# Joining and padding the loads of the weight tails in a two-block transformer kernel

### Which function is being tuned?

```python
# block 0
h = modulate(layer_norm(x, ln1_w, ln1_b), sh_msa, sc_msa)
x = x + g_msa * attention(h, wq, wk, wv, wo, wo_b)          # 16 heads of 9
h = modulate(layer_norm(x, ln2_w, ln2_b), sh_mlp, sc_mlp)
x = x + g_mlp * (gelu(h @ fc1_w + fc1_b) @ fc2_w + fc2_b)   # hidden 576
# block 1
qkv = modulate(ln(x), sh_msa, sc_msa) @ w_qkv + b_qkv
x = x + g_msa * (attention(qkv) @ w_proj + b_proj)
xn = modulate(ln(x), sh_mlp, sc_mlp)
cw = top-2-of-4 gate weights from xn @ w_gate
hmid = gelu(einsum('tc,ech->eth', xn, w1) + b1)
out = x + g_mlp * einsum('te,etc->tc', cw, einsum('eth,ehc->etc', hmid, w2) + b2)
```

### What does the change do?

Each set of tail loads into `w_tail` becomes one transfer of 32 rows per group; the host lays out the groups' copies, with zeros in rows 17 to 31. Four other loads are padded with zero rows: `ada_gt` from 17 to 32, `wo_m` from 108 to 112, `wo_t` from 37 to 48, and the last block of `w2_0` from 65 to 80. The instructions that read them keep their old rows, and the waits for the tails count one transfer. The order of issue stays.

```diff
--- before.py
+++ after.py
@@ -67,6 +67,7 @@
 LOGIT_BANK, UP1_BANK = 0, 3
 GD = (NHG - 1) * GW
 GL = GW + 1
+R0P, GDP, GLP = [-(-r // 16) * 16 for r in (R0 + 1, GD, GL)]
 
 
 
@@ -146,8 +147,8 @@
         ada_c1 = w1_m[:, HIDP:HIDP + 3 * NMOD * (D + 1)].rearrange("p (n f) -> p n f", n=3 * NMOD)
         w2_0 = sb("w2_0", [P, NM0, D])
         w2_1 = sb("w2_1", [P, NM1, D])
-        wo_m = sb("wo_m", [GD, 2, D])
-        wo_t = sb("wo_t", [GL, 2, D])
+        wo_m = sb("wo_m", [GDP, 2, D])
+        wo_t = sb("wo_t", [GLP, 2, D])
         b2_row = sb("b2_row", [P, E, D])
         gates = sb("gates", [P, 4, D])
         NC_ = (P, 8, 8, E, E, D)
@@ -339,8 +340,7 @@
         @block.sync
         def _(sp):
             def tails_in(lo, hi, groups, name):
-                for g in range(groups):
-                    sp.dma_start(w_tail[RG * g:RG * g + KT_, lo:hi], w_tails[:, lo:hi]).then_inc(s[name], 16)
+                sp.dma_start(w_tail[0:RG * groups, lo:hi], w_tails[0:RG * groups, lo:hi]).then_inc(s[name], 16)
 
             sp.dma_start(cst[:, :], consts).then_inc(s["consts_in"], 16)
             sp.dma_start(X[:, :, :].rearrange("p t d -> p (t d)"), x).then_inc(s["x_in"], 16)
@@ -348,11 +348,11 @@
             sp.dma_start(wq_m[:, 0, :], wqkv[:, 0, :]).then_inc(s["wq_in"], 16)
             tails_in(W_QKV[0], W_QKV[1], TU, "wt0_in")
             sp.dma_start(ada_g, ada_gates[0:P, :]).then_inc(s["adag_in"], 16)
-            sp.dma_start(ada_gt[0:KT_, :], ada_gates[P:D + 1, :]).then_inc(s["adag_in"], 16)
+            sp.dma_start(ada_gt[0:RG, :], ada_gates[P:P + RG, :]).then_inc(s["adag_in"], 16)
             sp.dma_start(wo_m[:, :, :], wo).then_inc(s["wo_in"], 16)
             sp.dma_start(wo_t[:, :, :], wo_tails).then_inc(s["wo_in"], 16)
             sp.dma_start(w2_0[:, 0:NM0 - 1, :], w2_a).then_inc(s["w2_in"], 16)
-            sp.dma_start(w2_0[0:R0 + 1, NM0 - 1, :], w2_last).then_inc(s["w2_in"], 16)
+            sp.dma_start(w2_0[0:R0P, NM0 - 1, :], w2_last).then_inc(s["w2_in"], 16)
             sp.dma_start(ada_c1, ada_cols[:, NMOD:, :]).then_inc(s["ada1_in"], 16)
             tails_in(W_FC1, W_GATE, 3, "wf_in")
             sp.dma_start(w1_m[:, 0:HIDP], w1[:, 0:HIDP]).then_inc(s["w1_in"], 16)
@@ -415,7 +415,7 @@
                 if i < 4:
                     w, m = (wo_m, wo_t)[i % 2], i // 2
                     r = (GD, GL)[i % 2]
-                    pool.tensor_tensor(w[:, m, :], w[:, m, :], gates[0:r, 2 * m, :], ALU.mult).then_inc(s["gated"], 1)
+                    pool.tensor_tensor(w[0:r, m, :], w[0:r, m, :], gates[0:r, 2 * m, :], ALU.mult).then_inc(s["gated"], 1)
                 elif i < GATED0 - 1:
                     m = 2 * (i - 4)
                     pool.tensor_tensor(w2_0[:, m:m + 2, :], w2_0[:, m:m + 2, :],
@@ -1058,7 +1058,7 @@
             transpose_main(0, 1)
             transpose_tails(0, 1)
             pe.wait_ge(s["wq_in"], 16)
-            pe.wait_ge(s["wt0_in"], 16 * TU)
+            pe.wait_ge(s["wt0_in"], 16)
             for u in range(U):
                 project_main(0, u)
                 project_tails(0, u)
@@ -1172,14 +1172,14 @@
                     pe.wait_ge(s["oTt_ev"], 1)
                 for j in range(TU):
                     t = u * TU + j
-                    mm(ps[:, PROJ_BANK[u], j * SU:j * SU + D], oT[:, t * P:(t + 1) * P], wo_m[:, 0, :], start=(j == 0), stop=False,
+                    mm(ps[:, PROJ_BANK[u], j * SU:j * SU + D], oT[:, t * P:(t + 1) * P], wo_m[0:GD, 0, :], start=(j == 0), stop=False,
                        skip_group_check=True)
 
             def project_last_heads0(u):
                 pe.wait_ge(s["oTt_ev"], u + 1)
                 for j in range(TU):
                     t = u * TU + j
-                    last = mm(ps[:, PROJ_BANK[u], j * SU:j * SU + D], oTt[0:GL, t * P:(t + 1) * P], wo_t[:, 0, :], start=False, stop=True,
+                    last = mm(ps[:, PROJ_BANK[u], j * SU:j * SU + D], oTt[0:GL, t * P:(t + 1) * P], wo_t[0:GL, 0, :], start=False, stop=True,
                               skip_group_check=True)
                 last.then_inc(s["proj_mm"], 1)
 
@@ -1276,7 +1276,7 @@
             project_first_heads0(1)
             project_last_heads0(1)
             up_main(0, range(1, NM0))
-            pe.wait_ge(s["wf_in"], 48)
+            pe.wait_ge(s["wf_in"], 16)
             up_tails(0, (0, 2, 4, 1, 3))
             keep_warm(4, 3)
             transpose_main(1, 1)
@@ -1291,7 +1291,7 @@
             down(2)
             down(3)
             pe.wait_ge(s["wq1_in"], 16)
-            pe.wait_ge(s["wt1_in"], 16 * TU)
+            pe.wait_ge(s["wt1_in"], 16)
             transpose_main(2, 0)
             transpose_tails(2, 0)
             keep_warm(7, 2)
@@ -1407,9 +1407,9 @@
             pe.transpose(ps[0:GW, OTT_BANK[1][0], 0:P], o_tok[:, 0, GD:D], idf[:, :]).then_inc(s["heads_tr"], 1)
             keep_warm(2, 1)
             pe.wait_ge(s["oT_ev"], U + 1)
-            mm(ps[:, PROJ_BANK[U], 0:D], oT[:, 0:P], wo_m[:, 1, :], start=True, stop=False)
+            mm(ps[:, PROJ_BANK[U], 0:D], oT[:, 0:P], wo_m[0:GD, 1, :], start=True, stop=False)
             pe.wait_ge(s["oTt_ev"], U + 1)
-            mm(ps[:, PROJ_BANK[U], 0:D], oTt[0:GL, 0:P], wo_t[:, 1, :], start=False, stop=True).then_inc(s["proj_mm"], 1)
+            mm(ps[:, PROJ_BANK[U], 0:D], oTt[0:GL, 0:P], wo_t[0:GL, 1, :], start=False, stop=True).then_inc(s["proj_mm"], 1)
 
             def up_tile(m, main):
                 to = ps[:, UP1_BANK + m // 4, P * (m % 4):P * (m % 4 + 1)]
@@ -1421,7 +1421,7 @@
                        start=False, stop=True, tile_position=(g, 0), skip_group_check=True).then_inc(s["up_mm"], 1)
 
             pe.wait_ge(s["we_in"], 16)
-            pe.wait_ge(s["wg_in"], 16 * NGR)
+            pe.wait_ge(s["wg_in"], 16)
             keep_warm(5, 8)
             transpose_main(3, 0)
             transpose_tails(3, 0)
@@ -1478,7 +1478,10 @@
         for lo in (0, 3):
             parts = [w[:, m * D:(m + 1) * D].T for m in (lo, lo + 1)]
             ada_cols += [c[0:P] for c in parts] + [grouped(tail(c, np.zeros((1, D + 1), np.float32))) for c in parts]
-    ada_gates = np.concatenate([w[:, m * D:(m + 1) * D] for w in ada_wb for m in (2, 5)], axis=1)
+    def padded(w, rows):
+        return np.concatenate([w, np.zeros((rows - len(w),) + w.shape[1:], np.float32)])
+
+    ada_gates = padded(np.concatenate([w[:, m * D:(m + 1) * D] for w in ada_wb for m in (2, 5)], axis=1), P + RG)
 
     one, none = np.ones(D, np.float32), np.zeros(D, np.float32)
     ln_w = [f[L0 + "ln1_w"], f[L0 + "ln2_w"], one, one]
@@ -1498,12 +1501,12 @@
     wo_b = [f[L0 + "wo_b"], f[L1 + "b_proj"]]
     shared = {
         "ada_cols": np.stack(ada_cols, axis=1), "ada_gates": ada_gates, "wqkv": np.stack([w[0:P] for w in wqkv], axis=1),
-        "w_tails": np.concatenate([tail(w, r[None]) for w, r in tails], axis=1),
-        "wo": np.stack([w[0:GD] for w in wo], axis=1),
-        "wo_tails": np.stack([np.concatenate([w[GD:D], r[None]]) for w, r in zip(wo, wo_b)], axis=1),
+        "w_tails": grouped(np.concatenate([tail(w, r[None]) for w, r in tails], axis=1)),
+        "wo": padded(np.stack([w[0:GD] for w in wo], axis=1), GDP),
+        "wo_tails": padded(np.stack([np.concatenate([w[GD:D], r[None]]) for w, r in zip(wo, wo_b)], axis=1), GLP),
         "w1": w1[0:P],
         "w2_a": f[L0 + "fc2_w"][0:(NM0 - 1) * P].reshape(NM0 - 1, P, D).transpose(1, 0, 2),
-        "w2_last": np.concatenate([f[L0 + "fc2_w"][(NM0 - 1) * P:], f[L0 + "fc2_b"][None]]),
+        "w2_last": padded(np.concatenate([f[L0 + "fc2_w"][(NM0 - 1) * P:], f[L0 + "fc2_b"][None]]), R0P),
         "w2_e": f[L1 + "w2"].reshape(NM1, P, D).transpose(1, 0, 2),
         "b2": f[L1 + "b2"].reshape(1, -1),
     }
```

### What does the profiler show before the change?

One profiled execution on the slowest core, in us unless ns is written; L12 is line 12 of the kernel. 1 busy time (PEld: TensorE's weight loads), 2 busy tenths in 40 slices (PEclk: granted clock), 3 DMA queues, 4 the chain that ended last, 5 costly groups with the idle time before them and its releaser, 6 DMA issues.

```text
span 147.3 us, 4059 instructions; the slowest of 8 cores (145.3 to 147.3 us)
## 1 busy us (share of the span) xinstructions
PE 129.2 (88%) x1173; PEld 72.2 (49%) x1173; DVE 96.3 (65%) x254; ACT 81.0 (55%) x172; POOL 57.4 (39%) x173
## 2 busy tenths in 40 slices
PE   5879989698999998787989999989878999869993
PEld 1345643253333333343444767944336576329882
DVE  0674689789798998989454537575868852234521
ACT  4434884336978888659684041256777969110410
POOL 7580678714573222223400688167166220032000
PEclk9999999959999999999999999999999999999999
DMA  4988121100101111001078000360000000000000
GB/s 121 200 193 272 57 85 44 31 18 16 24 18 31 22 27 33 18 18 28 14 250 186 36 28 28 105 240 30 28 13 2 4 0 7 0 2 4 0 0 20
DMA packets 7465, 8.30 MB, mean 56 GB/s; under 512 B 5366, under 2 KB 6156, under 8 KB 7120
## 3 DMA queue, kind: packets, MB, share of 16 engines
q1 hardware_dynamic: 7444, 8.04, 20.0%
HBM read 6.92 MB, written 0.07 MB: 47 GB/s over the span
## 4 chain that ended last, share of the span: by engine, by line
PE 57%; DVE 16%; issue 12%; DMA 7%; POOL 3%; ACT 2%; DVEq 1%; SPq 1%; POOLq 0%; ACTq 0%
PE ps L1143 8%; PE ps L1121 5%; DVE nmx L833 5%; PE ps L1100 4%; PE ps L1454 4%; DMA arena<-in_ada_cols 4%; PE ps L988 3%; DMA qmT<-qk 3%; PE ps L1417 3%; PE ps L1351 3%; PE ps L1364 3%; PE ps L1013 3%; PE ps L1086 2%; PE ps L1200 2%; PE ps L1321 2%
## 5 line engine op out<-in xcount | busy, mean ns | idle before, releaser
L615 ACT ACTIVATE arena<-ps 128x512 f32<-128x512 f32 x64 | 34.7, 595 | 14.1 <-PE ps L1121 12.3
L833 DVE TENSOR_REDUCE nmx<-ps 128x2 f32<-128x1024 f32 x32 | 38.1, 1219 | 3.4 <-PE ps L1100 2.9
L988 PE MATMUL ps<-warm 128*128 128x512 bf16 x75 | 23.0, 414 | 2.6 <-DVE warm L764 1.6
L1143 PE MATMUL ps<-arena,vS 128*32 128x256 f32 x256 | 17.5, 385 | 1.5 <-DVE o_tok L801 0.6
L440 POOL CAST qk<-nmx 128x2 bf16<-128x2 f32 x32 | 6.1, 192 | 24.4 <-DVE nmx L833 24.0
L1121 PE MATMUL ps<-qmT,kqT 64*128 64x256 bf16 x128 | 13.0, 276 | 2.8 <-DMA qmT<-qk 1.4
L1100 PE MATMUL ps<-kqT 64*128 64x512 bf16 x64 | 13.0, 398 | 0.7 <-DVE kqT L791 0.5
L988 PEld LDWEIGHTS ps<-warm 128*128 128x128 bf16 x75 | 7.3, 106 | 11.3 <-issue 8.3
L389 POOL TENSOR_TENSOR rstd<-ve,minus_half 128x2 f32<-128x2 f32 (+1 forms) x7 | 5.0, 714 | 16.8 <-DVE ve L712 16.8
L1143 PEld LDWEIGHTS ps<-arena,vS 128*32 128x32 f32 x256 | 6.8, 109 | 7.9 <-issue 5.7
L553 ACT ACTIVATE hT<-ps,ab_b,ab_a 128x256 f32<-128x256 f32 (+1 forms) x6 | 3.3, 545 | 13.5 <-PE ps L995 9.7
(11 more groups left out here) (193 smaller groups left out, 237.9 us busy)
## 6 DMA issues: line engine op xcount, KB each, us to landing
w<-in_w_e SPq DMA_DIRECT2D x1, 1296.0 KB, 9.5
w_m<-in_w SPq DMA_DIRECT2D x1, 1152.0 KB, 16.9
w_m<-in_ada_cols SPq DMA_DIRECT2D x1, 870.0 KB, 9.6
w_tail<-in_w_tails SPq DMA_DIRECT2D x4, 153.3 KB
qmT<-qk SPq DMA_TRANSPOSE x32, 2.3
wq_m<-in_wqkv SPq DMA_DIRECT2D x2, 216.0 KB, 8.4
w_m<-in_w SPq DMA_DIRECT2D x1, 320.0 KB, 13.2
arena<-in_ada_cols SPq DMA_DIRECT2D x1, 290.0 KB, 5.2
```

The source lines that it names most:

```text
L615: act.activation(prob0[:, g % NPROB, 2 * (n % 2) + hh, 2 * cp:2 * cp + 2, :].rearrange("p c q -> p (c q)"), ps[:, EX_BANK + v % NEX, :], A ...
L833: v.tensor_reduce(nmx[:, k, :], ps[:, b:b + 2, :], AX.X, ALU.max, negate=True).then_inc(a0["m_max"], 1)
L988: mm(ps[:, bank, :], warm[:, 0:P], warm[:, :], start=True, stop=True)
L1143: last = mm(ps[RG * h:RG * (h + 1), PV_BANK[g], 0:SU], vS[:, hg, c, h, :], prob0[:, g % NPROB, h, c, :], start=(c == 0), stop=(c == T - 1) ...
```

### How long did it take before?

| what | value |
| --- | --- |
| time, median of 3 runs | 149.29 us (148.85 to 149.47) |
| the profiled execution | 148.91 us, slowest core's span 147.3 us |
| spans of the 8 cores | 145.3 to 147.3 us |
| busy, slowest core | TensorE 88%, VectorE 65%, ScalarE 55%, GpSimd 39% |
| queue of all loads | 7444 packets, 8.04 MB |
| read from memory | 6.92 MB |
| tail loads into `w_tail` | x4 of 153.3 KB, x3 of 42.5 KB, x4 of 28.7 KB |

### What was predicted before the run?

Bound from 3 to 28 us by weights arriving, then the first transposing query transfers. Core ends near 145.3 us, 0.4 more for the slowest (145.7), plus 1.6 from span to time: 147.3 us, 8 in 10 between 146.0 and 149.1.

### Did it help?

New time over old: 1.0124, so slower.

The kernel with the change takes 150.98 us (median of 4 runs, 150.05 to 151.44), the one before 149.16 us in the same comparison (148.85 to 149.47): a ratio of 1.0124, 95% interval 1.0084 to 1.0164. It became slower, where faster was forecast. The medians here are of all executions, while the ratios, intervals and counts leave out slowed ones (a whole die slowed, or over 1.5% above the fastest of the same kernel).

A forecast was written before the change was run, and what follows sets the result against it.

The forecast's parts named there:

- The late tails are needed only near 129 us and have room.: Late tail loads: spreading them over all engines was taken as safe, since they are needed only near 129 us.
- The other side, 150.3 us.: Zeros and copies lengthen early loads, clock falls elsewhere: keeps 2 us, adds about 1; slower by over 0.5% given 0.07.
- 17-row loads sit in one engine's queue.: Core 2, 16 to 18 us: DMA share 0.06 read as 17-row loads in one engine's queue, behind evenly spread loads.
- The long landing of a transfer of queries falls to about 2.3 us, TensorE's wait of 1.4 us for it goes, and the clock dip with it.: Core 2, early: transposing transfer lands in about 2.3 us, not 5.8; TensorE's 1.4 us wait and clock dip until 34 go.
- Cores 2, 6 and 7 would then end like core 0: Ends of cores: these three would finish near core 0's 145.3 us; core 2 had ended at 147.3.

### Why was the prediction wrong?

The main cause of the measured outcome, 150.98 us against 149.16: the last set of tail loads, issued right behind the load of the experts' output biases, was spread over all DMA engines, and with it there that load landed later (up to 11.4 us after its issue, up to 9.7 before). GpSimd waits for those biases (line 428) before it takes the reciprocal root of the second normalisation (line 389), and on four of the eight cores of the profiled execution it came late. With the last set put back to four transfers of 17 rows the kernel took 148.95 us against 149.28; with the last set alone changed, 151.12 against 149.28; with the whole change, but GpSimd's two products with the biases and one with the experts' second weights moved behind the reciprocal root, 148.27 against 149.06 (ratio 0.9942, 0.9912 to 0.9971).

- **"The late tails are needed only near 129 us and have room."** This step failed. It asked when the tails are needed, not whom they disturb. The 17-row loads trickled through one engine (on core 3 a DMA share of 0.07 between 80 and 90 us); spread, they take most of a share of 0.42 there, and the biases land later, by a way that stays open (below). Before the change GpSimd's wait at line 389 was only 0.17 to 2.26 us, depending on the core, and on two cores nothing of it was to spare, as its product and the step of VectorE that the root waits for ended together. On core 3 the 1.53 us were used up, the reciprocal root came 1.94 us later, and the next one 3.47 us later, with the granted clock at 0.86 between 80 and 90 us.
- **The other side, 150.3 us.** The prediction gave it for early loads lengthened by zeros and copies, and a clock that falls elsewhere. That the measured 150.98 lies near it is luck as to the loads: with only the early loads lengthened and spread the kernel took 148.95 against 149.28. Nor are zeros needed in the late set: with each late transfer cut to 16 rows plus one row, so that this set loads no zero, the kernel still took 151.07 us against 149.06. A clock did fall elsewhere, on cores 3 and 6 behind the late reciprocal root.
- **17-row loads sit in one engine's queue.** This held. Between 16 and 18 us the DMA share of core 2 was 0.06, one engine of sixteen; after, it is 0.38 there and 0.01 in the next 2 us (0.45 before), so the loads are over by 18 us. The Trainium skill, page "DMA: Bandwidth & Descriptors", section "Why a DMA increments its semaphore by 16 and not by 1", says that a copy goes to the largest number of engines up to 16 that divides the slowest dimension of its source and of its destination, so 17 rows get one and 32 get sixteen. The trace agrees, and so does the run with four late transfers of 32 rows (151.64 us), which behaves like the joined one.
- **The long landing of a transfer of queries falls to about 2.3 us, TensorE's wait of 1.4 us for it goes, and the clock dip with it.** Half right. On core 2 the longest such landing fell only from 5.8 to 4.5 us, but it no longer held TensorE, and the clock stayed at 1.00 where it had been 0.78 and 0.69. On core 2 the stretch from the first to the last row maximum of block 0's attention shrank from 47.9 us (19.8 to 67.7) to 46.0 us (19.9 to 65.9).
- **"Cores 2, 6 and 7 would then end like core 0", so 2 us less for the slowest.** This step failed by itself, even without the late loads: with them put back, 148.95 against 149.28 (0.9948 to 1.0019). The five cores that kept their clock there before had little to gain: their stretch of row maxima was 45.6 to 46.6 us, and on the eight cores with the late loads put back it is 45.5 to 46.3. And a lowered clock comes back elsewhere: in that run one core had it at 130 to 135 us (0.72), another at 10 to 20 us (0.86), each ending at 147.4 us. Over the executions of that comparison a mean clock of 0.990 or less was seen on 43 of 128 cores before and 16 of 80 with the late set put back. Fewer, yet 8 of those 10 executions still had at least one, and the slowest core sets the time. Curing one place of such a fall on every core was booked as if it cured all of them.

What stays open is why the biases, issued 0.5 us ahead of the last tail set, are slowed by it. The Trainium skill, page "DMA: Bandwidth & Descriptors", section "Queues, rings and completion order", says that each engine takes up the descriptors of one ring in their order; by that alone a core's own tails don't get ahead of the biases on any engine. The trace's packets, told apart by their size (10,368 bytes for the experts' second weights, 2,304 for the biases, 9,232 for the tails), bear this out in part. On core 3 after, the second weights, which SyncE issues ahead of the biases, already landed 9.9 us after their issue, against 7.1 before (where core 2 had 9.5), and that core's first tail packet started only at 80.1 us, as the last packet of those weights ended (80.2): 2.8 of the 3.6 us by which its biases landed later came before its own tails moved. Cores 4 and 6 are alike (the weights 9.4 and 9.7 us against 8.0 and 7.7, the first tail packet at 80.2 and 80.6 us). On core 1 the weights were as before (9.0 us against 9.1), and 34 of the biases' 128 packets started after its own first tail packet.

After the change exactly one core of each neighbouring pair (0 and 1, 2 and 3, and so on) had the long landing: 11.1, 11.4, 10.8 and 11.3 us against 9.2, 8.6, 8.2 and 8.2. With the three products moved it was so again (10.6, 11.0, 11.1 and 9.5 us against 8.4, 8.0, 8.1 and 6.7), with four transfers of 32 rows in three pairs of the four; before the change only two pairs differed by more than 0.1 us (7.4 and 8.7, 9.7 and 7.8). That hints at a neighbour's transfers as the disturber. It is not shown: no run took the neighbour's load away, and the traces time each core by its own clock.

### What carries over to other kernels?

A transfer that is badly spread can be harmless because it is badly spread: before spreading it, look at what else is in flight when it starts, and at how long the engine that needs that had been waiting for something else anyway (here 0.17 to 2.26 us). Look for work on late data that stands in an engine's order ahead of something urgent: with the change in place, moving three such products turned a loss of 1.2% into a gain of 0.6%, some of which may be the move's own. And where the slowest of eight cores counts, an event that hits each core now and then must become rare, not just less frequent, before the time moves.

### What did the runs show of the hardware that was not expected?

- The cores whose granted clock fell ended some 1.5 us later: in the executions of the kernel before, the median span was 147.3 us with a mean clock of 0.990 or less and 145.8 us otherwise. The place of the fall made little difference where it was read: 147.3 us with it at 28 to 34 us, 147.4 us with it at 10 to 20 or at 130 to 135 us.
- In the windows read, the fall came with or after a stretch in which TensorE stood idle for some time: busy 0.70 of 2 us before 28 us, 3.39 of 5 us before 130 us, 7.86 of 10 us between 80 and 90 us. Such a stretch does not settle it: before the change, busy 1.14 of the 2 us before 28 us was followed by a fall on core 6, and 0.99 of the same 2 us on core 3 was not.
- A load's landing can depend on transfers issued after it, on its own core or on another: the biases took 6.5 to 9.2 us with the last tail set 20 us away, and 8.2 to 11.4 us with it right behind.
- A small step of VectorE took longer beside a product of GpSimd, as if held until its end: adding a constant to two values (line 712) took 0.17 us on six cores before the change, and 0.38 and 0.29 us on the two where GpSimd was in its product, and ended there within 0.03 us of it.
